# Gate logits from extra columns of two products, and adding stores of expert tiles for a join of one row per token

**Profiler page.** The page is one execution under the profiler, slowest core; times in us unless marked ns, Lnnn a source line. Parts: engine busy times, 40 slices in busy tenths (PEclk is TensorE's granted clock), DMA queues, the critical chain, the costliest instruction groups (busy, mean ns, idle before and its releaser), DMA issues.

```text
span 1205.5 us, 36700 instructions
## 1 busy us (share of the span) xinstructions
PE 1138.3 (94%) x13088; PEld 860.4 (71%) x13089; DVE 817.0 (68%) x2325; ACT 701.4 (58%) x1218; POOL 267.9 (22%) x371
## 2 busy tenths in 40 slices
PE   6999999999999999999999999999839999999964
PEld 4676677777777777777776777677628999999942
DVE  5566776767777777677776767677844666666667
ACT  4677776777777777776777777777513333333200
POOL 1011122222122122221221112212321222222233
PEclk9999999999999999999999999999958999999989
DMA  5321224111111111111110101100135222222165
GB/s 156 106 66 53 77 70 126 34 35 40 34 34 56 36 34 34 38 37 34 36 56 10 47 22 46 33 21 26 68 90 186 74 70 71 73 70 70 53 213 162
DMA packets 61141, 78.27 MB, mean 65 GB/s; under 512 B 13224, under 2 KB 46120, under 8 KB 60872
## 3 DMA queue, kind: packets, MB, share of 16 engines
q1 hardware_dynamic: 47224, 53.32, 15.2%
q0 software_dynamic: 6096, 15.66, 3.9%
q10 hardware_dynamic: 7680, 7.34, 1.9%
HBM read 51.32 MB, written 24.98 MB: 63 GB/s over the span
## 4 chain that ended last, share of the span: by engine, by line
PE 90%; DVE 3%; issue 3%; SPq 1%; DMA 1%; ACT 1%; DVEq 0%; POOL 0%; ACTq 0%; POOLq 0%
PE bank L1241 16%; PE quad L1251 11%; PE bank L1417 10%; PE quad L1429 9%; PE quad L1263 8%; PE bank L1318 7%; PE sums L1274 7%; PE bank L1362 5%; PE quad L1260 4%; PE bank L1234 3%; PE bank L1354 2%; PE bank L1389 2%; PE bank L1274 2%; PE bank L1371 1%; SPq L553 1%
## 5 line engine op out<-in xcount | busy, mean ns | idle before, releaser
L762 ACT ACTIVATE probs<-quad 125x1792 f32<-125x1792 f32 (+1 forms) x128 | 213.1, 1665 | 96.0 <-PE quad L1263 95.6
L843 ACT ACTIVATE scored_half<-quad 112x750 bf16<-112x750 f32 (+1 forms) x160 | 131.5, 822 | 65.0 <-PE quad L1251 64.9
L1000 DVE TENSOR_REDUCE row_max_A<-quad 112x2 f32<-112x750 f32 x128 | 120.3, 940 | 52.4 <-PE quad L1251 52.1
L1417 PE MATMUL bank<-tile_inT,tile_w 128*128 128x128 f32 x1008 | 125.0, 278 | 0.4 <-ACT tile_w L875 0.4
L1417 PEld LDWEIGHTS bank<-tile_inT,tile_w 128*128 128x128 f32 x1008 | 119.7, 195 | 0.8 <-ACT tile_w L875 0.8
L1429 PE MATMUL quad<-output_w,hiddenT 128*128 x504 | 119.1, 380 | 0.0
L1002 DVE TENSOR_REDUCE row_max_A<-scored_half 112x2 f32<-112x750 bf16 x128 | 118.5, 926 | 0.5 <-ACT scored_half L843 0.3
L1251 PE MATMUL quad<-kT_A,qT_A 32*112 32x375 f32 x1024 | 115.1, 519 | 1.3 <-DVE row_max_A L1000 1.1
L1168 DVE TENSOR_SCALAR hiddenT<-bank,hidden_b 128x128 f32<-128x128 f32 x252 | 71.0, 344 | 58.5 <-PE bank L1417 58.5
L1241 PE MATMUL bank<-ctxT,wxk 128*128 128x375 f32 x256 | 98.7, 509 | 5.9 <-DMA bxk<-in_bxk_dram 5.9
L724 POOL DMA_INDIRECT kept_dram<-tile_out,take_back x63 | 61.2, 972 | 186.3 <-DVE tile_out L1191 179.8
(11 more groups left out here) (209 smaller groups left out, 2036.5 us busy)
## 6 DMA issues: line engine op xcount, KB each, us to landing
ctxT<-in_ctxT_dram SPq DMA_DIRECT2D x32, 375.0 KB, 3.4
tile_in<-sent_dram SPq DMA_DIRECT2D x63, 129.0 KB, 2.0
join_in<-kept_dram SPq DMA_DIRECT2D x28, 256.0 KB, 3.2
hidden_w<-in_hidden_w_dram SPq DMA_DIRECT2D x8, 512.0 KB, 4.4
output_w<-in_output_w_dram SPq DMA_DIRECT2D x8, 512.0 KB, 5.9
x_in<-in_x_dram SPq DMA_DIRECT2D x32, 112.0 KB, 3.0
x_res<-in_x_dram SPq DMA_DIRECT2D x32, 112.0 KB, 2.0
kept_dram<-x_shift SPq DMA_DIRECT2D x32, 112.0 KB, 2.9
```

The costliest lines, as they stand in the source:

```text
L762: act.activation(probs[0:rows, t.buffer("probs", step), :, :], quad[0:rows, :, 0:U * T], ACT.Exp, scale=SCALE).then_inc(taken[kind_of(step ...
L843: act.activation(scored_half[:, t.buffer("half", step), 0:RT // 2 * n].rearrange("t (r s) -> t r s", s=n), quad[0:T, RT // 2:RT, 0:n], ACT ...
L1000: dve.tensor_reduce(row_max["A"][:, i:P // 2:ROWS], quad[0:T, 0:RT // 2, 0:S], AX_X, ALU.max).then_inc(taken[kind], 1)
L1417: mm = pe.matmul(hidden_bank[k][:, f * P:(f + 1) * P], tile_w[:, k, c, f * P:(f + 1) * P], tile_inT[:, k, c, :], start=c == 0, stop=c == D ...
```

**Starting point.**

| what | before |
|---|---|
| median of 3 runs | 1204.95 us (1204.78 to 1205.46) |
| the profiled execution's own time | 1207.23 us |
| span of the profile | 1205.5 us |
| busy: TensorE, VectorE, ScalarE, GpSimd | 94%, 68%, 58%, 22% |
| 120 to 775 us: TensorE, VectorE, ScalarE busy | 654.59, 463.17, 471.18 of 655.00 us |
| 840 to 900 us: TensorE, VectorE busy | 37.61, 39.91 of 60.00 us |
| 900 to 1100 us: TensorE, VectorE busy | 193.25, 119.45 of 200.00 us |
| 1160 to 1190 us: TensorE, VectorE busy | 21.21, 27.32 of 30.00 us |
| TensorE, E.out's and C.v's products of 256 columns | 34.3 and 33.4 us |
| moved by DMA | 78.27 MB |

**Computes.**

```python
x = x + tanh(g_xattn) * cross_attention(layernorm(x), ctx, ctx)     # x: 32 x 112 x 256, ctx: 32 x 375 x 256
src = layernorm(x)
# --- the block that is added with tanh(g_ffn):
h = ln(src + self_attention(src), ln1_g, ln1_b)
gates = softmax(h @ gW + gb)                       # 8 experts
top2_scores, top2_idx = top_k(gates, 2)
ff = sum over the two: score * (relu(h @ W1[e] + b1[e]) @ W2[e] + b2[e])     # 256 -> 512 -> 256
x = x + tanh(g_ffn) * ln(h + ff, ln2_g, ln2_b)
```

**Change tried.** The gate's weights, times the layer norm's gain, are folded into the self attention's value weights and output weights once, as 8 extra columns. E.out and C.v so give 264 columns, and VectorE makes the logits from the extra ones, the mean and the inverse deviation. E.xT and the product of E.gate are gone; the copy of a row for its second expert is a step of its own (E.copy). The written order is a new one. The tails are zeroed after item 29 instead of item 30, from one row of zeros. The store of an expert tile adds to one zeroed row per token, and waits for the store before it. The join loads one row per token; ScalarE scales it and GpSimd adds the residual.

```diff
-KEPT, AT_X1 = TOP + 1, TOP
+KEPT, AT_SUM, AT_X1 = 2, 0, 1
+LAST_KNOWN = NB - 3
+BEHIND = (NB - 1 - LAST_KNOWN) * T + P
...
-EXPERTS = Plan(NT, 9, TR, {"A": 0, "B": 1, "D": 2}, ["A.x", "B.hT", "D.y"], {})
+EXPERTS = Plan(NT, NT, 1, {"A": 0, "B": 1, "D": 2}, ["A.x", "B.hT", "D.y"], {})
...
-JOIN = Plan(JT, 8, JR, {"A": 0, "B": 1}, ["A.add", "B.norm"], {})
+JOIN = Plan(JT, JT, 1, {"A": 0, "G": 1, "V": 1, "R": 3, "S": 4}, ["A.add", "G.gain", "V.power", "R.scale", "S.store"], {})
...
+        wsv, wso = (sb(n, [P, DC, D + E]) for n in ("wsv", "wso"))
...
     # SyncE, E.rank: the tails
-                    elif step == "E.rank" and t.p is None and t.item("E") == NB - 2:
+                    elif step == "E.rank" and t.item("E") == LAST_KNOWN:
...
     # SyncE, F.shift
+                        sp.dma_start(kept_rows(n, AT_SUM).rearrange("n (h d) -> n h d", h=2),
+                                     zero_row[0:T, 0:D // 2].unsqueeze(1).to_broadcast([T, 2, D // 2])).then_inc(sums_zeroed, DMA)
...
     # SyncE, join
-                    sp.dma_start(join_in[:, k, :, :], kept[bass.ds(n * P, P), 0:TOP, :]).then_inc(join_loaded[k], DMA)
+                    sp.dma_start(join_in[:, k, :], kept[n * P:(n + 1) * P, AT_SUM, :]).then_inc(join_loaded[k], DMA)
...
     # GpSimd, experts
+                    if t.later("D", 1):
+                        pool.wait_ge(out_stored[1 - k], t.dmas("D", k))
                     pool.indirect_dma_start(out=io["kept"], out_offset=bass.IndirectOffsetOnAxis(
-                        ap=take_back[:, k, :], axis=0), in_=tile_out[:, k, :], in_offset=None).then_inc(out_stored[k], DMA)
+                        ap=take_back[:, k, :], axis=0), in_=tile_out[:, k, :], in_offset=None,
+                        compute_op=ALU.add).then_inc(out_stored[k], DMA)
...
     # GpSimd, join
+                if t.active("R"):
+                    n, k = t.item("R"), t.slot("R", RR)
+                    pool.wait_ge(join_scaled, n + 1)
+                    pool.tensor_tensor(result[:, k, :], result[:, k, :], x1_in[:, n * D:(n + 1) * D],
+                                       ALU.add).then_inc(join_summed, 1)
...
     # ScalarE, join
+                    act.activation(result[:, k, :], join_gain[:, t.slot("R", JR), :], ACT.Copy,
+                                   scale=join_inv[:, t.slot("R", JR), :]).then_inc(join_scaled, 1)
...
     # VectorE, E.gate
-                        dve.tensor_tensor(logits[:, :], bank[0:T, 0:E], gate_b[0:T, :], ALU.add).then_inc(taken["E.gate"], 1)
     # VectorE, C.v, E.out and E.norm
+                        dve.tensor_tensor(y_gate[:, t.slot("C", 3), :], bank[0:T, D:D + E], out_gate[0:T, :], ALU.add)
...
+                        dve.tensor_tensor(row_gate[:, t.slot("E"), :], bank[0:T, D:D + E], y_gate[:, t.slot("E", 3), :], ALU.add).then_inc(row_gated, 1)
...
+                        dve.scalar_tensor_tensor(centred[:, :], minus_gain[0:T, :], moments["E"][:, 0:1], row_gate[:, t.slot("E"), :],
+                                                 ALU.mult, ALU.add).then_inc(row_centred, 1)
...
+                        dve.scalar_tensor_tensor(logits[:, t.slot("E"), :], centred[:, :], inv_std["E"][:, :], gate_shift[0:T, :],
+                                                 ALU.mult, ALU.add).then_inc(logits_made, 1)
...
     # VectorE, join
-                    dve.scalar_tensor_tensor(result[:, kB, :], join_gain[:, :], join_inv[:, kB, :], x1_in[:, bass.ds(t.item("B", D), D)],
-                                             ALU.mult, ALU.add).then_inc(result_steps, 1)
...
     # TensorE
-                            mm = pe.matmul(bank[0:T, 0:D], attT[s][:, c, :], (wxo if s == "F" else wso)[:, c, :],
+                            mm = pe.matmul(bank[0:T, 0:n], attT[s][:, c, :], (wxo if s == "F" else wso)[:, c, :],
                                            start=c == 0, stop=c == DC - 1)
-                    elif step == "E.xT":
-                        pe.wait_ge(gained, t.item("E", 2, 2))
-                        transpose_cols(t, step, xm[:, k, 0, 0:D], T, DC)
-                    elif step == "E.gate":
-                        pe.wait_ge(taken["E.xT"], t.item("E", 1, 1))
-                        for c in range(DC):
-                            mm = pe.matmul(bank[0:T, 0:E], xmT[:, c, :], gate_w[:, c, :], start=c == 0, stop=c == DC - 1)
-                        mm.then_inc(made[kind], 1)
...
-                            mm = pe.matmul(bank[0:T, 0:D], yT[:, c, :], wsv[:, c, :], start=c == 0, stop=c == DC - 1)
+                            mm = pe.matmul(bank[0:T, 0:D + E], yT[:, c, :], wsv[:, c, :], start=c == 0, stop=c == DC - 1)
...
     # TensorE, join
-                    for i in range(TOP):
-                        mm = pe.matmul(join_bank[k][:, 0:D], ident[:, :], join_in[:, k, i, :], start=i == 0, stop=i == TOP - 1)
```

More of the change, by code:

```diff
@@ new lines @@
+    A.k0 A.xT S.set A.k1 A.q A.v0 N.ln S.mask N.ln M.max0 A.k0 M.max1 M.max2 A.v1 A.xT M.max3 A.k1 A.q N.load M.mT
+    B.s0 A.v0 M.max0 B.s1 N.load A.v1 B.pv0 N.ln M.max1 N.ln B.pv1 N.load A.xT B.s2 N.load A.k0 M.max2 B.pv2 M.max3
+    A.k1 A.q M.mT A.k0 B.s0 W.fold B.s1 B.pv0 W.gate0 A.k1 F.load F.res M.max0 F.oN A.v0 M.max1 A.v1 F.aT M.max2
+    F.res A.xT B.pv1 M.max3 F.out A.q F.norm B.s2 M.mT W.gate1 A.v0 B.s0 B.pv2 N.ln F.load N.ln F.load A.xT A.v1
+    N.load B.s1 F.oN A.v0 M.max0 A.v1 F.aT C.yT M.max1 A.k0 B.s2 C.qk0 F.out M.max2 C.qk1 C.bias W.gate2 M.max3
@@ new lines @@
+    F.norm N.load F.shift A.q A.k1 M.mT X.max A.xT B.pv0 B.s0 C.bias X.mT C.v F.shift A.q M.max0 C.yT B.pv1 B.pv2
+    M.max1 C.qk0 F.oN N.ln D.s A.k0 C.v M.max2 D.pv F.aT B.s1 F.res F.out B.pv0 M.max3 B.pv1 E.oN B.s2 M.mT A.k1
+    C.qk1 F.res M.max0 B.pv2 F.norm E.aT B.s0 A.k0 A.xT F.oN X.max C.yT F.aT B.pv0 B.s1 C.qk0 E.out B.s2 F.out C.v
+    X.mT M.max1 F.res B.pv1 B.pv2 F.norm E.norm D.s F.oN C.yT C.qk1 M.max2 D.pv N.load M.max3 C.qk0 E.oN F.load M.mT
+    X.max E.aT A.k1 B.s0 E.out A.q E.norm X.mT B.s1 A.v0 A.v1 E.gate M.max0 E.pick A.v0 F.load M.max1 B.pv0 A.v1
@@ L222 @@
     {"bank": (3, {"A.k", "A.v", "A.xT", "A.q", "M.mT", "F.oN", "F.aT", "F.out", "C.yT", "C.qk", "C.v",
-                  "X.mT", "W.fold", "E.oN", "E.aT", "E.out", "E.xT", "E.gate", "E.rank", "D.pv"}),
+                  "X.mT", "W.gate", "W.fold", "E.oN", "E.aT", "E.out", "E.rank", "D.pv"}),
      "quad": (1, {"M.max", "X.max", "B.s", "D.s"}),
@@ L231 @@
 TR = 6
-EXPERTS = Plan(NT, 9, TR, {"A": 0, "B": 1, "D": 2}, ["A.x", "B.hT", "D.y"], {})
+EXPERTS = Plan(NT, NT, 1, {"A": 0, "B": 1, "D": 2}, ["A.x", "B.hT", "D.y"], {})
 JT = NB * T // P
 JR = 4
-JOIN = Plan(JT, 8, JR, {"A": 0, "B": 1}, ["A.add", "B.norm"], {})
+JL = 7
+RR = 8
+JOIN = Plan(JT, JT, 1, {"A": 0, "G": 1, "V": 1, "R": 3, "S": 4}, ["A.add", "G.gain", "V.power", "R.scale", "S.store"], {})
 X1_PARTS = 4
-assert JT % X1_PARTS == 0
+assert JT % X1_PARTS == 0 and JT % 2 == 0
 def build(nc, io):
@@ L273, in build @@
         gate_b = sb("gate_b", [P, E])
+        gate_parts = sb("gate_parts", [P, 2, DC, E])
+        minus_gain, gate_shift, out_gate = (sb(n, [P, E]) for n in ("minus_gain", "gate_shift", "out_gate"))
+        zero_row = sb("zero_row", [P, SENT // 2])
+        next_i = sb("next_i", [P, E], I32)
         hidden_w = sb("hidden_w", [P, DC, E * F])
@@ L380, in build @@
         join_inv = sb("join_inv", [P, JR, 1])
[L381 to L386, removed]
+        join_gain = sb("join_gain", [P, JR, D])
+        result = sb("result", [P, RR, D])
+        in_psum = [k for k in ATTENTION.repeats if k != "E.gate" and k.split(".")[1] not in
+                   ("load", "ln", "norm", "pick", "send", "shift", "bias", "res", "set", "mask", "copy")]
         made = {k: sem("made_" + k.replace(".", "_")) for k in in_psum}
@@ L396, in build @@
         plan_steps = sem("plan_steps")
-        zero_set = sem("zero_set")
+        gate_made, row_gated, row_centred, logits_made = (sem(n) for n in ("gate_made", "row_gated", "row_centred", "logits_made"))
         rows_known = sem("rows_known")
@@ L411, in build @@
         x1_loaded = sem("x1_loaded")
-        join_loaded = [sem(f"join_loaded{i}") for i in range(JR)]
-        result_stored = [sem(f"result_stored{i}") for i in range(JR)]
-        join_added = sem("join_added")
+        join_loaded = [sem(f"join_loaded{i}") for i in range(JL)]
+        result_stored = [sem(f"result_stored{i}") for i in range(RR)]
         join_measured = sem("join_measured")
@@ L592, in turn @@
                     load_weights(stage)
-                if 3 <= n < 3 + E // 2:
-                    for e in range(2 * (n - 3), 2 * (n - 3) + 2):
+                if n == 6:
+                    sp.wait_ge(taken["W.gate"], 3)
+                if 6 <= n < 6 + E // 2:
+                    for e in range(2 * (n - 6), 2 * (n - 6) + 2):
                         sp.dma_start(hidden_w[:, :, e * F:(e + 1) * F],
@@ L599, in turn @@
                                      allow_slow_non_contiguous=True).then_inc(moe_loaded, DMA)
```

(125 more changed lines are left out.)

191 lines of the change are left out of this document (82 added, 109 removed), and 4 rows, old and new, of the table ORDER.

**Estimate beforehand.** The prediction priced three successive stages, attention bound by TensorE, experts with TensorE needing 3.73 us per tile, and the join with VectorE work per item: 1205 - 27 - 8 - 15 + 13 = 1168 us, range 1145 to 1206.

**After the run.** Slower: a run takes 1.6% more time than it did.

| what | before | after |
|---|---|---|
| median | 1205.17 us (8 runs) | 1224.75 us (8 runs, 1222.34 to 1225.63) |
| ratio to before | | 1.0161, 95% interval 1.0150 to 1.0172 |
| the profiled execution's own time, span | 1207.23, 1205.5 us | 1227.11, 1225.3 us |
| first tile loaded from (attention and routing) | 903.80 us | 900.50 us |
| from there to the landing of the last expert store | 246.3 us | 283.8 us |

The kernel became slower by 1.6%. By the three stages, the difference of the two spans is -3.3 + 37.5 - 14.4 = +19.8 us: all of it is lost in the expert stage, the join gives back 14.4 us, and attention with the passage to the experts gives 3.3 us.

The account below looks back on a forecast made before the run.

Parts of the forecast that it names:

- the term "13 us" for the serial adding stores: In the experts: the waiting, adding stores' round becomes 3.95 us instead of 3.4, so 63 tiles lose 13 us.
- The gate work on TensorE: In attention: dropping transposes of xm and gate products frees 30.7 us; after added costs, 27 us were taken.
- The order was already dense: In attention: the written order of steps was already dense; part of the reasoning for the 27 us gain.
- The passage to the experts: Between attention and experts: with tails zeroed earlier, the first tile loads near 896 us instead of 903.8; 8 us gained.
- In the join: In the last 55 us: less VectorE work per item and no sum on TensorE; 15 us gained.
- The small adds: In the join: half of VectorE's small adds go, worth 2 us.
- The way to the other side: In the experts: an adding store taking 4.7 us instead of 3.4 loses 60 us, ending at about 1215 us; slower had 0.11.

**Why the prediction failed.**

The forecast was 1168 us, faster; measured were 1224.75 us, slower than the 1205.17 us before. Of the 57 us between forecast and measurement, 24.5 us lie in the expert stage and 32 us in attention with the passage to the experts.

**The main cause: the round of the adding stores.** Each store of an expert tile now adds to a row of `kept` in DRAM, and waits for the landing of the one before it. The stores came 4.28 us apart, where TensorE needs about 3.7 us per tile, and over 63 tiles the stage grew from 246.3 to 283.8 us. With the adding taken away and the wait kept (a row then holds only one of a token's two results) the kernel took 1192.4 us; with the adding kept, to rows of their own, and the wait taken away it took 1191.64 us in one run. So the cause is the pair, an adding store in a serial chain, and it costs 32 to 33 us. Without it the rest of the change makes the kernel 1.1% faster than before.

**The step that failed there** was the term "13 us" for the serial adding stores, and in it the price of the adding. I took a plain round as 0.97 us of issue plus 2.41 us of landing, 3.4 us. That reading was wrong: the 2.41 us already began with the issue (in the kernel before both start at 1147.69 us). A plain store that waited for the one before it had a round of 2.68 us, 2.41 and then 0.27 us to the next issue. I then guessed 0.55 us for the adding. It cost 1.6 us of a round: the mean round was 4.28 us, and less the 0.27 us that is a landing of 4.0 us from the start of the issue (median 3.9) instead of 2.41. The longer issue on GpSimd, 1.55 against 0.97 us, lies inside it. The two errors partly cancelled, which was luck: 3.95 us were forecast for the round, 4.28 measured. Once the round is longer than TensorE's 3.7 us, every further tenth counts 63 times, and the 0.33 us missed make 21 of the 24.5 us. The Trainium skill, "DMA: Bandwidth & Descriptors", section "Rules for kernel authors", says that an accumulating DMA reads its destination and writes it later, and that nothing holds the bytes in between, so that the next one has to wait. No run here shows two adding stores on one row without the wait. The measured landing is longer with adding, but no run separates what part of it is the reading.

**The gate work on TensorE was priced too high.** 27 us were forecast for dropping the gate's transposes and products, 30.7 us of busy time. Putting as many instructions back, 27.4 us of busy time by the groups, moved the first tile's load by 16.3 us and the last item's routing by 17.7 us. In a stream of matmuls the busy times of neighbours overlap: four products of 264 columns have a mean of 398 ns each, 1.59 us together, and the timeline shows all four done in 1.05 to 1.14 us. Union, not sum, is what an engine gains: TensorE's busy time up to 900 us, where overlaps are counted once, fell from 867 to 851 us, by 16 us. The Trainium skill, "TensorE: Matmul & The Clock Gate", section "Step-by-step: what each phase is for", says that the drain of one matmul overlaps the fill of the next; the four products agree.

**"The order was already dense" was no longer true.** The forecast took the written order of steps as dense, so that TensorE would meet no new waits. From 20 to 840 us it was idle for 2.8 us before and for 10.7 us after. 4.3 us of it are short waits for ScalarE's probabilities between 120 and 775 us, which did not occur before. With the order of before and the gate columns those waits are there too (4.8 us), so the new order alone does not make them. With TensorE's gate work put back beside the output product they stayed at 4.3 us, so less work on TensorE alone does not either; their cause stays open. Of 27 us forecast, 8.4 us came by the last item's routing (884.7 against 893.1 us).

**The passage to the experts was forecast to shrink by 8 us, and it grew by 5.** The tails are the rows of zeros behind each expert's rows, which must have landed before the last sends. I had them out of the way once they began an item earlier. They did begin 16 us earlier (865.90 against 881.94 us), but with two items still to come each has to cover 112 rows more: 355 instead of 242 KB per expert, 22.2 instead of 14.4 us for the eight. They landed by 892.9 us, 8 us after the last item's routing (its last operation starts at 884.7 us, and at 893.1 before), and four sends waited behind them instead of two. So 15.8 us passed from that routing to the first tile, where 10.7 had before, and the first tile came only 3.3 us earlier, all of attention's gain included. With the order of before, in which they began at 882.48 us, the first tile came at 916.38 us and the kernel took 1240.23 us, with the last sends waiting 18 us for them. What the kernel would gain with shorter tails stays open, as storing them in half as many pieces did not shorten them (23.5 against 22.2 us).

**In the join the number came, but in part by luck.** The forecast took 15 us off it, by moving the final operation off VectorE, halving the small adds and dropping the sum on TensorE; 14.4 us came. 3.4 us of them have another source, which the forecast did not name: the change also writes the join's turns out where the kernel before loops. With the gate columns and the old two-row join, written out, the join took 52.0 us instead of 55.4. The other 11.0 us are the new form's. VectorE starts 2.3 us after the last landing instead of 4.8, as it no longer waits for the sum on TensorE, and an item takes it 1.18 us (two take 2.35) instead of 1.44 in the written-out old form. The small adds gave nothing. Their 2 us were to come from half as many operations, but the 28 of one column took 4.3 us before and the 14 of two columns take 6.6 us after:

```profile
L1217 DVE TENSOR_SCALAR join_moments<-join_moments 128x1 f32<-128x1 f32 x28 | 4.3, 154 | 1.0
```

```profile
L1290 DVE TENSOR_SCALAR join_moments<-join_moments 128x2 f32<-128x2 f32 x14 | 6.6, 468 | 0.5
```

**The way to the other side** was named rightly, a longer round of the stores, but with 4.7 us, and slower had a chance of 0.11. It needed only 4.28 us, because the gains beside it were about a third of what was counted (17.7 of 50 us).

**What to carry to other kernels.**

When an operation moves into a chain that waits for itself, price its whole round (issue to landing, read once and not added up) against the pace of the stage, and multiply the excess by the number of rounds. Price removed matmuls by the stretch that they take in the timeline, not by count times mean, since the sum counts overlaps twice. And when a wait is moved earlier, ask what more it has to cover because of that, and who else now waits for it.

**What the runs showed of the hardware.**

- An indirect store of 128 rows of 1 KB that adds takes 1.55 us of issue on GpSimd, a plain one 0.96 to 0.97; from issue to landing it takes 3.8 to 4.0 us (medians of five kernels) against 2.4 in three with plain stores. In a serial chain the adding round was 4.28 us in the mean and a plain one 2.68. With 3.7 us between the stores and no wait, the adding lengthened the stage of 63 tiles by 3 us.
- SyncE's zero stores of 355 KB, each behind a load of its row number, came every 3.0 us with pieces of 516 bytes and every 3.2 us with pieces of 1032 bytes. The loads of the row number themselves took 0.48 us at the shortest and 1.5 to 1.7 us in the median beside these stores.
- In the join, VectorE's scaling of 128x256 from SBUF, beside busy ScalarE and GpSimd, had a mean of 568 ns, with a median of 470 and a longest of 721; from PSUM before, the mean was 466 to 470 ns.
